# A new written-out order on three engines, and three more groups of mask tests on VectorE, in a graph attention layer

## The edit

All operations are kept. Their written order changes on TensorE, ScalarE and VectorE, and the list of upper test groups that VectorE makes has 23 entries instead of 20 (6 of the first 16, which are 512 columns wide, as before, and 17 instead of 14 of the other 32, which are 256 wide). One wait is added ahead of the second copy of `s_row`, since that copy now stands earlier. The diff, cut to its core:

```diff
-DVE_TESTS = (1, 4, 7, 10, 11, 13, 17, 21, 22, 25, 30, 33, 35, 36, 37, 38, 39, 41, 44, 47)
+DVE_TESTS = (1, 2, 3, 7, 10, 13, 17, 19, 22, 24, 29, 30, 31, 32, 33, 34, 36, 37, 38, 41, 42, 43, 44)
...
             def rows_of_s_again():
-
+                pe.wait_ge(xT_loaded[0], 16)
...
+            rows_of_s_again()
             rows_of_d(0)
+            rows_of_d(1)
             rows_of_s(0)
-            rows_of_d(1)
-            rows_of_s_again()
...
+            threshold(0)
+            group_h(11)
             group_h(12)
+            main(0, 0, 0)
             stats(8)
-            threshold(0)
             group_h(13)
             stats(9)
+            main(0, 0, 1)
+            stats(10)
+            main_unit(0, 1)
+            stats(11)
             group_h(14)
+            stats(12)
             group_h(15)
-            stats(10)
-            main_unit(0, 0)
-            main(0, 1, 0)
-            stats(11)
-            main(0, 1, 1)
             main_unit(0, 2)
...
@@ copy_s, VectorE @@
                 else:
                     dve.wait_ge(s_made, 2)
+                    wait(dve, upper_dve, tests_before(NH, True))
...
@@ the end of block 2's tests, ScalarE @@
-            test_upper(46)
             test_above(2, 6, 0)
             test_above(2, 6, 1)
+            test_above(2, 6, 2)
             copy_sums(3)
-            test_above(2, 6, 2)
             test_above(2, 6, 3)
...
@@ the first units, VectorE @@
             valid_masks(0)
-            valid_masks(1)
             test_upper(13)
             weights_of_sums()
+            valid_masks(1)
+            valid_masks(2)
             products(0)
+            products(1)
             branch_masks(0)
-            products(1)
-            valid_masks(2)
+            branch_masks(1)
+            copy_s(1)
+            branch_masks(2)
+            valid_masks(3)
             lows(0)
-            branch_masks(1)
-            valid_masks(3)
+            lows(1)
+            lows(2)
             valid_masks(4)
-            branch_masks(2)
             branch_masks(3)
-            lows(1)
+            lows(3)
+            lows(4)
             valid_masks(5)
+            lows(5)
             branch_masks(4)
             branch_masks(5)
-            lows(2)
             valid_masks(6)
-            lows(3)
             valid_masks(7)
             branch_masks(6)
             branch_masks(7)
-            lows(4)
+            lows(6)
+            lows(7)
+            row_factors(0)
             valid_masks(8)
-            branch_masks(8)
-            row_factors(0)
             row_thresholds(0)
+            test_upper(17)
             valid_masks(9)
-            copy_s(1)
-            branch_masks(9)
-            lows(5)
...
@@ the last threshold, VectorE @@
             valid_masks(30)
-            branch_masks(28)
-            test_upper(44)
-            norm_stats(0)
-            norm_sums(0)
-            test_upper(47)
+            valid_masks(31)
             branch_masks(29)
             branch_masks(30)
-            valid_masks(31)
+            branch_masks(31)
             cut_masks(21)
-            branch_masks(31)
             cut_lower_masks(21)
+            scale_lower(0)
             cut_masks(22)
             cut_lower_masks(22)
-            normalise(0)
             row_factors(3)
+            scale_upper(1)
             row_thresholds(3)
-            add_x(1)
             cut_masks(23)
```

More of the change, by code:

```diff
@@ L470, in main_unit @@
                     main(n, u, t)
+            rows_of_s_again()
             rows_of_d(0)
+            rows_of_d(1)
             rows_of_s(0)
-            rows_of_d(1)
-            rows_of_s_again()
-            for q in range(2, 5):
-                rows_of_d(q)
+            rows_of_d(2)
+            rows_of_d(3)
+            rows_of_d(4)
+            rows_of_d(5)
             group_h(0)
-            for q in range(5, 8):
-                rows_of_d(q)
+            rows_of_d(6)
+            rows_of_d(7)
@@ L481, in _ @@
             group_h(1)
+            group_h(2)
+            group_h(3)
             rows_of_s(1)
-            for k in range(2, 8):
-                group_h(k)
+            group_h(4)
+            group_h(5)
             stats(0)
+            stats(1)
+            group_h(6)
+            group_h(7)
             group_h(8)
-            stats(1)
             group_h(9)
[L489 to L492, removed]
+            stats(2)
@@ L493, in _ @@
+            stats(3)
+            stats(4)
+            stats(5)
             stats(6)
             stats(7)
+            group_h(10)
             sums_to_rows(0)
+            threshold(0)
+            group_h(11)
             group_h(12)
+            main(0, 0, 0)
             stats(8)
-            threshold(0)
             group_h(13)
             stats(9)
+            main(0, 0, 1)
+            stats(10)
+            main_unit(0, 1)
+            stats(11)
             group_h(14)
+            stats(12)
@@ L502, in _ @@
             group_h(15)
-            stats(10)
-            main_unit(0, 0)
-            main(0, 1, 0)
-            stats(11)
-            main(0, 1, 1)
-            main_unit(0, 2)
-            for k in range(12, 16):
-                stats(k)
-            main(0, 3, 0)
+            main_unit(0, 2)
+            main_unit(0, 3)
+            stats(13)
+            stats(14)
+            stats(15)
+            main(0, 4, 0)
             sums_to_rows(1)
-            main(0, 3, 1)
-            main_unit(0, 4)
+            main(0, 4, 1)
@@ L515, in _ @@
+            main(0, 5, 0)
             threshold(1)
-            stats(16)
-            main_unit(0, 5)
+            main(0, 5, 1)
             main_unit(0, 6)
             main_unit(0, 7)
+            main(1, 0, 0)
+            stats(16)
+            main(1, 0, 1)
+            main(1, 1, 0)
             stats(17)
-            main_unit(1, 0)
-            main_unit(1, 1)
             stats(18)
+            main(1, 1, 1)
             main_unit(1, 2)
             stats(19)
-            main_unit(1, 3)
+            main(1, 3, 0)
@@ L527, in _ @@
             stats(20)
+            main(1, 3, 1)
+            stats(21)
+            stats(22)
+            stats(23)
             main(1, 4, 0)
-            for k in range(21, 24):
-                stats(k)
+            sums_to_rows(2)
             main(1, 4, 1)
-            sums_to_rows(2)
-            main_unit(1, 5)
+            main(1, 5, 0)
             threshold(2)
+            main(1, 5, 1)
             main_unit(1, 6)
-            main_unit(1, 7)
+            main(1, 7, 0)
             stats(24)
+            main(1, 7, 1)
@@ L538, in _ @@
             main_unit(2, 0)
-            main(2, 1, 0)
+            main_unit(2, 1)
             stats(25)
-            main(2, 1, 1)
+            stats(26)
             main_unit(2, 2)
-            stats(26)
-            main_unit(2, 3)
             stats(27)
+            main(2, 3, 0)
+            stats(28)
+            main(2, 3, 1)
             main_unit(2, 4)
-            for k in range(28, 32):
-                stats(k)
+            stats(29)
+            stats(30)
+            stats(31)
@@ L645, in _ @@
             test_upper(0)
-            test_upper(2)
-            test_upper(3)
+            test_upper(4)
             test_upper(5)
@@ L652, in _ @@
             copy_h(1)
+            node_exps()
             test_upper(9)
-            node_exps()
-            for k in range(2, 7):
-                copy_h(k)
+            test_upper(11)
+            copy_h(2)
+            copy_h(3)
+            copy_h(4)
+            copy_h(5)
             test_upper(12)
+            copy_h(6)
+            row_exps()
             copy_h(7)
             test_upper(14)
+            test_upper(15)
             copy_h(8)
             copy_h(9)
-            test_upper(15)
+            copy_sums(0)
+            test_upper(16)
+            test_upper(18)
+            log_mantissa(0)
             copy_h(10)
-            copy_sums(0)
-            row_exps()
+            above_unit(0, 0)
+            test_above(0, 1, 0)
+            test_above(0, 1, 1)
             copy_h(11)
-            log_mantissa(0)
+            test_above(0, 1, 2)
+            test_above(0, 1, 3)
+            above_unit(0, 2)
             copy_h(12)
-            above_unit(0, 0)
+            above_unit(0, 3)
             copy_h(13)
-            above_unit(0, 1)
-            test_above(0, 2, 0)
-            test_above(0, 2, 1)
+            above_unit(0, 4)
             copy_h(14)
[L675 to L679, removed]
-            copy_h(15)
[L681 to L686, removed]
+            above_unit(0, 5)
+            test_above(0, 6, 0)
+            copy_h(15)
             copy_sums(1)
-            test_above(0, 5, 3)
-            test_above(0, 6, 0)
-            test_upper(18)
             test_above(0, 6, 1)
@@ L694, in _ @@
             test_above(0, 7, 0)
+            test_above(0, 7, 1)
             log_mantissa(1)
-            test_above(0, 7, 1)
-            test_upper(19)
```

(314 more changed lines are left out.)

## The program it belongs to

```python
h = x @ W
e = leaky_relu((h @ a_src)[:, None] + (h @ a_dst)[None, :], 0.2)
valid = (adj > 0) & (h.sum(axis=1) != 0)[None, :]
att = where(valid, softmax(where(valid, e, NEG), axis=1), 0.0)
L = valid.sum(axis=1)
top = att.max(axis=1)
attention = where(att >= 1e-4, att, 0.0) * L[:, None]
attention = where((top > 1e-4)[:, None], attention, 0.0)
out = layernorm(x + elu(h + attention @ h))
```

## The kernel as it stood

| | |
|---|---|
| time, median of 3 runs (lowest to highest) | 209.78 us (209.47 to 210.51) |
| span of the profiled execution | 208.2 us, cores 204.4 to 208.2 us |
| TensorE matmul busy | 168.2 us (81%) |
| VectorE busy | 172.6 us (83%) |
| ScalarE busy | 181.0 us (87%) |
| DMA queue of the loads | 39.00 MB, 58.4% of the 16 engines' span |
| the chain that ended last | TensorE 16%, VectorE 6%, ScalarE 1% of the span |

### Profiler output for the unedited kernel

One profiled execution on the slowest core, in us unless ns is written; L12 is line 12 of the kernel. 1 busy time (PEld: TensorE's weight loads), 2 busy tenths in 40 slices (PEclk: granted clock), 3 DMA queues, 4 the chain that ended last, 5 costly groups with the idle time before them and its releaser, 6 DMA issues. The chain is left out here.

```text
span 208.2 us, 4747 instructions; the slowest of 8 cores (204.4 to 208.2 us)
## 1 busy us (share of the span) xinstructions
PE 168.2 (81%) x1752; PEld 135.0 (65%) x1752; DVE 172.6 (83%) x394; ACT 181.0 (87%) x504; POOL 11.9 (6%) x29
## 2 busy tenths in 40 slices
PE   1475629857386896968999999989999999999970
PEld 0122418646274785856888877778788888888860
DVE  0159999997799999999999899999999567479454
ACT  2089999999599999999999999999999879999311
POOL 7000100000000000000000000000001001014103
PEclk9999985979669999999999999999999999999996
DMA  3999949689999799991079989553750000000100
GB/s 26 315 316 298 351 156 335 203 234 290 323 315 307 234 310 308 305 301 68 3 217 282 315 261 310 236 205 116 290 203 3 0 17 13 0 16 0 38 3 25
DMA packets 8550, 39.29 MB, mean 189 GB/s; under 512 B 976, under 2 KB 3408, under 8 KB 4432
## 3 DMA queue, kind: packets, MB, share of 16 engines
q1 hardware_dynamic: 8528, 39.00, 58.4%
HBM read 38.47 MB, written 0.52 MB: 187 GB/s over the span
## 5 line engine op out<-in xcount | busy, mean ns | idle before, releaser
L458 PE MATMUL acc<-WBD,T 128*128 128x256 bf16 x512 | 113.0, 273 | 0.0
L595 ACT ACTIVATE above<-rows,tab 128x256 fp8e4<-128x256 f32 x256 | 103.3, 779 | 0.9 <-PE rows L437 0.9
L458 PE MATMUL acc<-WBD,C 128*128 128x256 bf16 x256 | 56.8, 273 | 2.5 <-DVE T L917 2.3
L458 PE MATMUL acc<-WBD,xT_all 128*128 128x256 bf16 x256 | 56.4, 273 | 0.2 <-DVE T L917 0.2
L458 PEld LDWEIGHTS acc<-WBD,T 128*128 128x128 fp8e5 x512 | 50.1, 98 | 5.5
L809 DVE TENSOR_SCALAR V<-adj 128x2048 uint8<-128x2048 int32 x32 | 39.2, 1233 | 2.8 <-DMA adj<-adj 2.3
L582 ACT ACTIVATE C<-rows,tab 128x512 fp8e4<-128x512 f32 x40 | 24.5, 817 | 9.0 <-PE rows L365 9.0
L458 PEld LDWEIGHTS acc<-WBD,C 128*128 128x128 fp8e5 x256 | 25.0, 98 | 8.2 <-issue 2.4
L609 ACT ACTIVATE WBD<-acc,DB 128x128 f32<-128x128 f32 x104 | 29.1, 517 | 0.3 <-PE acc L387 0.2
L387 PE MATMUL acc<-W_sb,xT_all 128*128 128x128 f32 x128 | 22.0, 328 | 8.9 <-ACT WBD L609 8.6
L458 PEld LDWEIGHTS acc<-WBD,xT_all 128*128 128x128 fp8e5 x256 | 25.0, 98 | 4.3 <-issue 0.8
(11 more groups left out here) (95 smaller groups left out, 154.0 us busy)
## 6 DMA issues: line engine op xcount, KB each, us to landing
adj<-adj SPq DMA_DIRECT2D x32, 1024.0 KB, 7.5
xT_all<-xT SPq DMA_DIRECT2D x8, 512.0 KB, 10.4
xN<-x SPq DMA_DIRECT2D x1, 512.0 KB, 12.9
out<-xN SPq DMA_DIRECT2D x8, 64.0 KB, 1.5
accS<-WT SPq DMA_DIRECT2D x1, 64.0 KB, 1.9
W_sb<-W SPq DMA_DIRECT2D x1, 64.0 KB, 6.4
id_sb<-ident SPq DMA_DIRECT2D x1, 64.0 KB, 13.5
a_sb<-a_cols SPq DMA_DIRECT2D x1, 1.0 KB, 1.9
```

The lines of the kernel that those rows point to most:

```text
L458: last = nc.tensor.matmul(acc_of(j)[:, side * 2 * F:(side + 1) * 2 * F], masks[:, i, t * P:(t + 1) * P].bitcast(fp8e5), moving[:, c, side, :],
L595: last = nc.scalar.activation(by_chunk(above[:, k % NA], k)[:, i, :].bitcast(fp8), thr[n][:, 0:BLOCKS[n]], ACT.Relu, scale=-BIG, bias=tab[ ...
```

## Forecast, written ahead of the run

The prediction took the end to follow the start of TensorE's last 304 matmuls, which waits for VectorE's last mask; 0.8 - 1.1 - 1.3 = -1.6 us gave 208.2 us, range 205.5 to 210.9 us.

## Measured

Faster: a run takes 1.1% less time than it did.

| | before | after |
|---|---|---|
| time, median of 4 runs each (lowest to highest) | 209.62 us (209.05 to 210.51) | 207.49 us (206.69 to 208.13) |
| ratio, 95% interval | | 0.9891 (0.9856 to 0.9926) |
| span of the profiled execution | 208.2 us | 205.6 us |
| start of the last 304 matmuls, slowest core | 168.60 us | 165.99 us |
| VectorE, ScalarE busy | 172.6, 181.0 us | 174.1, 176.2 us |

The kernel became 1.1% faster. The page of after, slowest core: busy time and instructions of each engine; the span in 40 slices, in tenths, with TensorE's granted clock; the shares of the chain that ended last.

The account below looks back on a forecast made before the run.

Parts of the forecast that it names:

- The last 304 matmuls keep their 33.2 us, so the time moves with their start: TensorE behind the last block's threshold: 304 matmuls, 33.2 us without a gap, order kept, so their start sets the time.
- That start waits for VectorE's last mask: Ahead of the last run: VectorE's last branch mask (161.0 us) feeds sums, ScalarE's copy, unit 22's cuts and row factors.
- VectorE's work ahead of the mask grows by 0.8 us: VectorE before its last mask: tests add 3.4 us, seven epilogue operations take away 1.9, `cut_masks(21)` 0.7; mask 0.8 us later.
- the 3.4 us of the sum: VectorE ahead of its last mask: three more groups of four 256-wide tests, 0.28 us each, add 3.4 us.
- The path from the mask to the row factors gets 1.1 us shorter: Last mask to row factors: two ScalarE tests instead of four behind its copy, moved cut fills VectorE's wait; 1.1 us off.
- 1.3 us of the 2.3 us wait for adjacency data go away, as four more `lows` stand ahead of unit 8: VectorE's 2.3 us adjacency wait should mostly vanish behind four more `lows` ahead of unit 8; counted as 1.3 us.
- ScalarE, relieved of three groups, is not needed for more: ScalarE, three test groups lighter: claimed not needed for any further gain; no size given.
- TensorE can follow by 1.6 us, as its early gaps are larger: TensorE must reach the threshold 1.6 us earlier; full in the middle, but its gaps before are larger than this.
- 0.8 - 1.3: Terms for the last mask's time: 0.8 us later by VectorE's work, 1.3 us earlier by less waiting for adjacency data.

## Looking back

### Why the prediction came out

The forecast was a time of 208.2 us, 1.6 us less than before. Measured were 2.1 us less between the medians (209.62 and 207.49 us), or 1.1%. The main cause: in the kernel before, VectorE set the end. On all eight cores its busy time in the first 60 us and the start of the last block's 304 matmuls added up to 212.9 to 213.5 us, so each us that one core waited there longer than another was a us at its end. The new order let VectorE wait 3.5 us less up to its last branch mask (14.2 instead of 17.7 us idle at the same 144 us of work, on the slowest cores), so that mask came at 158.3 instead of 161.7 us, and the 304 matmuls started at 166.0 instead of 168.6 us. It works only with both halves of the change. Three groups of tests moved to VectorE in the old order cost 1.0% (ratio 1.0103); the new order with 20 groups there gave 1.0041; both together give 0.9891. With the new order the move of the groups is thus worth 1.5% (0.9891 / 1.0041 = 0.985), in the old one it cost 1.0%.

Point by point:

- *The last 304 matmuls keep their 33.2 us, so the time moves with their start.* Right: 33.20 us in both, start 2.6 us earlier, span 2.6 us shorter on the slowest core.
- *That start waits for VectorE's last mask.* Right of the kernel before: with the three groups added to VectorE in the old order, mask and start both moved by 2.93 us. It no longer held behind the change: TensorE came to the last threshold 0.67 us after it was ready, and leaving out 15 tests of VectorE (3.5 us of its busy time from 100 to 160 us) moved neither the time (ratio 0.9879) nor the start on the slowest core (165.98 us).
- *VectorE's work ahead of the mask grows by 0.8 us.* It grew by 0.06 us. The added tests took the 3.4 us of the sum (29.2 instead of 25.8 us for all tests). The moved epilogue operations took about 2.2 us instead of 1.9 us, and the 16 `lows`, which nobody changed, 21.2 instead of 21.7 us. Putting the seven epilogue operations back (with ScalarE's two `exp_negative` steps) gave a ratio of 0.9927 and a start 1.05 us later on the slowest core, so moving them behind the mask is likely part of the gain; the intervals overlap.
- *The path from the mask to the row factors gets 1.1 us shorter.* Its ScalarE and VectorE part did: from the end of TensorE's sums to the start of the row factors it took 3.38 us before (162.39 to 165.77) and 2.33 us after (160.21 to 162.54). The whole path did not, and here the step failed: from the end of the mask it took 4.07 us before (161.70 to 165.77) and 4.28 us after (158.26 to 162.54). TensorE, busy with products, finished the sums only 1.95 us after the mask, where before it took 0.69 us; the forecast had no term for that.
- *1.3 us of the 2.3 us wait for adjacency data go away, as four more `lows` stand ahead of unit 8.* The wait went to nothing, but not as described. It stood ahead of the mask of unit 7, where two more `lows` stand (ahead of unit 8 it is three), and that mask started 1.8 us earlier than before without waiting, so the data came earlier and was not merely covered by other work. The first 20 us gave another 2.1 us that the sum did not have, and a new wait of 2.6 us for block 1's transposed sums took some back. In all 3.5 us of idle time went instead of 1.3 us.
- *ScalarE, relieved of three groups, is not needed for more.* The forecast gave that relief no term of its own, and it was worth one. With the three groups back on ScalarE and nothing else changed, the ratio was 1.0041: ScalarE stood in the chain from 96 to 145 us, VectorE idled for 6.7 of the 45 us from 100 us on, and the last run started at 168.87 us.
- *TensorE can follow by 1.6 us, as its early gaps are larger.* Right: it followed by 2.6 us. It then became the limit itself, without a gap from 66 us to 199 us. The "Identifying Performance Opportunities" section of the Trainium skill's page "Perfetto Trace Analysis" warns that the most-contended engine may change over time, and that matmul busy share is not a good measure of how close TensorE is to its limit. Here the whole-span shares (82%, 85%, 86%) hardly tell the three engines apart; the chain and the run with VectorE made lighter do.

So the forecast stood near the result partly by luck. It had the mask 0.5 us earlier (0.8 - 1.3) and it came 3.4 us earlier; it had the path from the mask to the last run 1.1 us shorter and it became 0.8 us longer (6.90 us before, 7.73 us after, 0.67 us of that TensorE's own delay at the threshold). The two errors, 2.9 us and 1.9 us, went against each other.

What stays open: how much of the gain the early tests, the adjacency wait and the deferred epilogue each bring by themselves. With TensorE's old order under the rest of the change the program took 11.7% longer than before, and with TensorE's new order alone 17.9% longer, so the orders can't be mixed that coarsely to find out.

### What to carry to other kernels

Where three engines run near full, add up the idle time of the engine in the last chain up to its last hand-over, and compare it between cores: if idle time and the start of the final run rise together, early waits are the time, however far from the end they lie. Try a move of work between engines together with the order it needs: here the three groups alone gave 1.0103, the new order alone 1.0041, and both together 0.9891. Written orders on engines that feed one another are one schedule: here one of them swapped alone cost 11.7% or 17.9%, over ten times what the schedule gained.

### What the runs showed of the hardware

From 60 to 70 us the granted clock of TensorE was lower in the new order than in the old one, and the forecast had no term for it. TensorE's timeline of after (with idle time before), and its granted clock in stretches of 5 us (length, busy, clock, DMA share, GB/s):

```profile
59.95 0.69 PE L437 MATMUL rows<-id_sb,small 128*128 128x128 f32 x2 [3.54 <-DVE small L960]
...
66.13 0.37 PE L458 MATMUL acc<-WBD,C 128*128 128x256 bf16 x1 [2.07 <-issue]
66.29 0.42 PE L458 MATMUL acc<-WBD,T 128*128 128x256 bf16 x1
66.51 0.42 PE L458 MATMUL acc<-WBD,C 128*128 128x256 bf16 x1
```

```profile
60.00:65.00 5.00, 4.05 (x18) 0.50 0.78 262
65.00:70.00 5.00, 3.87 (x24) 0.50 1.02 326
70.00:75.00 5.00, 5.00 (x72) 0.82 0.89 275
```

After 3.54 us of waiting for the first threshold, the granted clock was 0.50 (1.2 GHz) from 60 to 70 us, a stretch with another wait of 2.07 us in it. On the other seven cores it was 0.50 to 0.76 from 60 to 65 us. On the slowest core a matmul took 0.42 us and followed the one before by 0.21 us, against 33.20 us / 304 = 0.109 us at full clock. In the kernel before that clock was 0.92 from 60 to 65 us and 1.00 from 65 to 70 us. The chain of after runs through this stretch: its first 16 products took 3.57 us there, where 16 took 1.85 us soon after, from 72.87 us on. The Trainium skill's page "TensorE: Matmul & The Clock Gate", section "What's actually happening", has the slow level as the default, with activity releasing it; the trace agrees with 0.50 behind the wait and, with TensorE busy without a gap from 66 us on, 0.82 from 70 us and 1.00 from 75 us. How much time the wait and the clock cost together was not tried.
